# Wider steps in an attention drain, and the experts' output bias moved from TensorE to VectorE

**Trace summary.** One profiled execution on the slowest core, in us unless ns is written; L12 is line 12 of the kernel. 1 busy time (PEld: TensorE's weight loads), 2 busy tenths in 40 slices (PEclk: granted clock), 3 DMA queues, 4 the chain that ended last, 5 costly groups with the idle time before them and its releaser, 6 DMA issues.

```text
span 169.7 us, 3375 instructions; the slowest of 8 cores (167.8 to 169.7 us)
## 1 busy us (share of the span) xinstructions
PE 161.8 (95%) x1280; PEld 95.5 (56%) x1280; DVE 125.3 (74%) x274; ACT 107.1 (63%) x206; POOL 34.3 (20%) x53
## 2 busy tenths in 40 slices
PE   6799999999998999899998999999999999999993
PEld 2343545433443344334453335569999888997892
DVE  1886999999998999999899923385288594233534
ACT  3241757999999899996969997443434434533420
POOL 8714447766101941010000100000000000000000
PEclk9978999999999999999999999999999999999999
DMA  4450113404233221403120000000000000100001
GB/s 119 115 119 2 45 47 70 155 18 118 93 95 125 74 86 49 113 19 98 45 68 4 6 0 4 0 0 0 6 0 0 0 4 0 62 0 4 0 0 62
DMA packets 8242, 7.75 MB, mean 46 GB/s; under 512 B 1793, under 2 KB 6337, under 8 KB 8162
## 3 DMA queue, kind: packets, MB, share of 16 engines
q1 hardware_dynamic: 7744, 6.54, 13.6%
q0 software_dynamic: 192, 0.92, 2.1%
q10 hardware_dynamic: 290, 0.07, 0.2%
HBM read 4.12 MB, written 0.52 MB: 27 GB/s over the span
## 4 chain that ended last, share of the span: by engine, by line
PE 84%; DVE 8%; ACT 3%; DMA 2%; issue 1%; DVEq 0%
PE PS L700 18%; PE PS L679 16%; PE PS L834 16%; PE PS L723 5%; PE PS L725 4%; PE PS L724 4%; PE PS L664 4%; DVE rowmax L1028 3%; PE PS L653 3%; PE PS L730 2%; DMA x_in<-in_x 2%; PE PS L555 2%; PE PS L633 2%; ACT probs L904 2%; PE PS L550 1%; PE PS L561 1%
## 5 line engine op out<-in xcount | busy, mean ns | idle before, releaser
L1028 DVE TENSOR_REDUCE rowmax<-PS 128x2 f32<-128x1024 f32 x64 | 74.1, 1219 | 2.9 <-PE PS L664 2.4
L904 ACT ACTIVATE probs<-PS 128x512 f32<-128x512 f32 x128 | 67.8, 595 | 6.4 <-PE PS L679 5.4
L700 PE MATMUL PS<-probs,V 128*32 128x256 f32 x512 | 40.7, 391 | 1.7 <-ACT full L919 1.7
L679 PE MATMUL PS<-Qst,Kst 32*128 32x512 f32 x128 | 36.9, 495 | 0.2 <-DVE full L1036 0.2
L976 ACT ACTIVATE probs<-PS,b 128x512 f32<-128x512 f32 x28 | 19.2, 688 | 21.9 <-PE PS L725 21.5
L664 PE MATMUL PS<-Kst,Qst 32*128 32x512 f32 x128 | 32.0, 494 | 0.0
L1104 DVE SCALAR_TENSOR_TENSOR x_in<-PS,weight,x_in 128x128 f32<-128x128 f32 x56 | 15.8, 344 | 19.5 <-PE PS L834 19.4
L679 PEld LDWEIGHTS PS<-Qst,Kst 32*128 32x128 f32 x128 | 16.1, 181 | 23.5 <-issue 13.3
L834 PEld LDWEIGHTS PS<-w,probs 128*128 128x128 f32 x224 | 26.8, 192 | 1.0
L834 PE MATMUL PS<-w,probs 128*128 128x128 f32 x224 | 27.0, 275 | 0.0
L700 PEld LDWEIGHTS PS<-probs,V 128*32 128x32 f32 x512 | 10.3, 108 | 17.7 <-ACT probs L904 13.4
(11 more groups left out here) (115 smaller groups left out, 142.0 us busy)
## 6 DMA issues: line engine op xcount, KB each, us to landing
w<-in_w SPq DMA_DIRECT2D x2, 512.0 KB, 4.5
w<-in_w SPq DMA_DIRECT2D x4, 256.0 KB, 3.1
Kst<-whole_hi SPq DMA_DIRECT2D x14, 64.0 KB, 2.1
Qst<-whole_hi SPq DMA_DIRECT2D x14, 64.0 KB, 2.1
x_in<-in_x SPq DMA_DIRECT2D x2, 256.0 KB, 5.4
Kst<-whole_lo SPq DMA_DIRECT2D x7, 64.0 KB, 2.1
Qst<-whole_lo SPq DMA_DIRECT2D x7, 64.0 KB, 2.2
WT<-in_WT SPq DMA_DIRECT2D x1, 256.0 KB, 6.6
```

Of the source, the lines that this page charges most:

```text
L679: pe.matmul(st_bank(J * w + i), Kst[b][rows, g, q * P:(q + 1) * P], Qst[b][rows, g, :], start=True, stop=True).then_inc(st_ready, 1)
L700: last = pe.matmul(ctx_bank[32 * j:32 * j + 32, queries], values[:, at:at + 32], probs[:, w % PROBS_RING, j, queries], start=first, stop=l ...
L904: act.activation(probs[:, w % PROBS_RING, B_HEADS[i], :], st_bank(n), ACT.Exp)\
L1028: dve.reduce_max(rowmax[k % 2][:, 2 * p:2 * p + 2, q], PS[:, 2 * p:2 * p + 2, :], AX_X).then_inc(max_taken, 1)
```

**Starting point.**

- Time of the runs: 173.34, 174.4 and 189.76 us, median 174.4 us
- Profiled execution: 171.76 us; the slowest core's span is 169.7 us
- Busy over the span: PE 95%, VectorE 74%, ScalarE 63%, GpSimd 20%
- Chain that ended last: PE 84%, VectorE 8%, ScalarE 3%
- Granted TensorE clock: 0.99 to 1.0 of full speed on all cores
- VectorE idle before adding an expert (L1104): 19.5 us in 56 instructions, ended by PE L834
- ScalarE idle before the hidden layer's relu (L976): 21.9 us in 28 instructions, ended by PE L725

**Reference program.**

```python
x = x + attention(layernorm(x))        # x: (16, 512, 128) float32, 16 heads of 8, ALiBi slopes,
                                       # LoRA of rank 8 on q, k, v, o; it returns its input + rezero * out
xf = layernorm(x)                      # "x2" in the kernel: the turned, normalised residual
logits = xf @ gate_w + gate_b          # 8 experts
probs = softmax(logits)
gates, expert_idx = top_k(probs, 2)
h = relu(einsum('nc,ech->neh', xf, w1) + b1)          # hidden 256
expert_out = einsum('neh,ehc->nec', h, w2) + b2       # b2: (8, 128)
out = einsum('ne,nec->nc', weights, expert_out)       # weights: the two gates, zero elsewhere
x = x + out
```

**Change tried.** Three things. In the drain, the four turned scores of a step are issued together, into a ring of six banks instead of four fixed ones, and a weighing takes all 512 queries at once. The turned residual of sequence 0 moves one slot ahead, as does its gate product, and VectorE reads it from PSUM itself (rounded part, rest, and a plain copy for the gate) where ScalarE copied it first. The two products with b2 and the turns of the gate weights are gone; b2 is loaded into all 128 partitions, and VectorE adds each expert's share, weight times b2, to the residual: four shares of sequence 0 directly behind its gate weights, the others behind the addition of chosen experts.

```diff
-DRAIN_BANKS = (4, 5, 2, 3)
+DRAIN_BANKS = (0, 1, 4, 5, 2, 3)
+WHOLE_FROM = STEPS - LAG - 1
...
-             29: ["out0"], 35: ["x2_0"], 36: ["gate0"]}.get(t, [])
+             29: ["out0"], 34: ["x2_0"], 35: ["gate0"]}.get(t, [])
...
-SMALL_AFTER_OUT = {2: "ctx1_1", 3: "attn1", 4: "out1", 5: "wT0", 6: "x2_1", 7: "b2_0", 10: "wT1", 12: "b2_1"}
+SMALL_AFTER_OUT = {2: "ctx1_1", 3: "attn1", 4: "out1", 6: "x2_1"}
+
+
+SHARES_AHEAD = 4
+SHARES_AFTER = {3: [(0, 4)], 5: [(0, 5)], 6: [(0, 6), (0, 7)], 9: [(1, 0), (1, 1)], 10: [(1, 2)], 11: [(1, 3)], 12: [(1, 4)],
+                13: [(1, 5)], 14: [(1, 6)], 15: [(1, 7)]}
...
+                if k == B2_BEHIND:
+                    sp.dma_start(b2_all[:, :, :].rearrange("p e c -> p (e c)"), d["b2"].broadcast_to([P, E * C])).then_inc(b2_in, 16)
...
+            def weigh_whole(w):
+                weigh_queries(w, True, True, slice(0, S)).then_inc(probs_used, 2)
...
                 for side in range(2):
-                    if b_step:
...
-                        score_t(w, 2 * side)
-                        score_t(w, 2 * side + 1)
+                    if t <= STEPS:
+                        if b_step:
+                            score_t(w, 2 * side)
+                            score_t(w, 2 * side + 1)
+                    elif side == 0 and b_step:
+                        for i in range(J):
+                            score_t(w, i)
...
-                    if 0 <= unit < 2 * STEPS:
+                    if 0 <= unit < 2 * WHOLE_FROM:
                         weigh(unit // 2, unit % 2)
...
-                    if t == STEPS + LAG and side == 0:
-                        hidden(EARLY_IN_SLOT[t])
+                if t > STEPS:
+                    weigh_whole(w - 2)
...
+            def take_x2(b):
+
+                turned = small_of(f"x2_{b}")
+                dve.wait_ge(small_filled, small_before(f"x2_{b}") + 1)
+                dve.tensor_copy(x_hi[b], turned).then_inc(x_split, 1)
+                dve.wait_ge(x_split, 2 * b + 1)
+                dve.tensor_tensor(x_lo[b], turned, x_hi[b].bitcast(F32), ALU.subtract).then_inc(x_split, 1)
+                dve.tensor_copy(xnT[b][:, :], turned).then_inc(small_emptied, 1)
...
+            def add_share(b, e, to):
+
+                for q in range(QT):
+                    last = dve.scalar_tensor_tensor(out=to[:, q, :], in0=b2_all[:, e, :], scalar=weight[b][:, q, e:e + 1],
+                                                    in1=to[:, q, :], op0=ALU.mult, op1=ALU.add)
+                link(last)
+
+            def shares_of_x1(b):
+
+                dve.wait_ge(b2_in, 16)
+                dve.wait_ge(weight_ready, b + 1)
+                for e in range(SHARES_AHEAD):
+                    add_share(b, e, X1[b])
...
                 if t == 38:
                     gate_weights(0)
+                    shares_of_x1(0)
...
             for n in range(Y_LAG, EXPERTS + Y_LAG):
...
                 if n == 8:
-                    add_b2(0, n - Y_LAG - 1)
                     gate_weights(1)
-                if n == 13:
-                    add_b2(1, n - Y_LAG - 1)
                 add_expert(n - Y_LAG)
+                for b, e in SHARES_AFTER.get(n, ()):
+                    dve.wait_ge(weight_ready, b + 1)
+                    dve.wait_ge(y_added, n - Y_LAG + 1)
+                    add_share(b, e, X1[b] if n - Y_LAG < E * b else acc[b])
```

More of the change, by code:

```diff
@@ L82 @@
 PROBS_RING = 3
-W1_BEHIND, W2_BEHIND = (1, 2), (3, 4, 5, 6)
+W1_BEHIND, W2_BEHIND, B2_BEHIND = (1, 2), (3, 4, 5, 6), 7
 EXPERTS = B * E
@@ L235, in layer @@
         b1 = sb("b1", [P, E * FC])
-        b2 = sb("b2", [QT * E, S])
-        wT = [sb(f"wT{b}", [QT * E, P]) for b in range(B)]
+        b2_all = sb("b2_all", [P, E, C])
         gate_w = sb("gate_w", [P, E])
@@ L258, in layer @@
         w1_in, w2_in, gate_in, b_in = sem("w1_in"), sem("w2_in"), sem("gate_in"), sem("b_in")
+        b2_in = sem("b2_in")
         small_filled, small_emptied = sem("small_filled"), sem("small_emptied")
@@ L335, in st_bank, with drain_bank @@
         def st_bank(n):
-            return PS[:, DRAIN_BANKS[n % J] if in_drain(n) else ring_bank(n), :]
+            return PS[:, drain_bank(n) if in_drain(n) else ring_bank(n), :]
+        def drain_bank(n):
+            return DRAIN_BANKS[(n - J * (STEPS - LAG)) % len(DRAIN_BANKS)]
         def place_group(eng, k):
@@ L370, in _ @@
             sp.dma_start(b1[:, :], d["b1T"]).then_inc(b_in, 16)
-            sp.dma_start(b2[:, :], d["b2"]).then_inc(b_in, 16)
             place_group(sp, 1)
@@ L566, in pass_small @@
                 kind, _, rest = name.partition("_")
-                b = int(name[-1]) if kind in ("x2", "b2") else int(kind[-1])
+                b = int(name[-1]) if kind == "x2" else int(kind[-1])
                 small = small_of(name)
@@ L607, in pass_small @@
                     last = turn(small, xn[b], normalised, QT * (b + 1))
[L608 to L616, removed]
                 else:
@@ L669, in score_t @@
                 rows = head_rows(B_HEADS[i])
[L670 to L676, removed]
+                n = J * w + i
+                if not in_drain(n):
+                    ring_free(n)
+                elif in_drain(n - len(DRAIN_BANKS)):
+                    pe.wait_ge(probs_ready, n - len(DRAIN_BANKS) + 1)
+                elif drain_bank(n) < A_BANKS:
+                    pe.wait_ge(max_taken, 2 * STEPS - 1 + drain_bank(n) // 2)
                 else:
-                    pe.wait_ge(probs_ready, J * (w - 1) + i + 1)
+                    emptied(last_ring_tile(drain_bank(n)))
                 pe.matmul(st_bank(J * w + i), Kst[b][rows, g, q * P:(q + 1) * P], Qst[b][rows, g, :],
@@ L682, in weigh, with weigh_queries @@
             def weigh(w, half):
+                weigh_queries(w, half == 0, half == 1, slice(half * HALF, (half + 1) * HALF)).then_inc(probs_used, 1)
+            def weigh_whole(w):
+                weigh_queries(w, True, True, slice(0, S)).then_inc(probs_used, 2)
+            def weigh_queries(w, opens, closes, queries):
                 b, g, q = slot_of_step(w)
                 pe.wait_ge(probs_ready, J * (w + 1))
-                first = q == 0 and g % 2 == 0 and half == 0
-                last_one = q == QT - 1 and g % 2 == 1 and half == 1
-                if w % BSTEPS == 0 and half == 0:
+                first = q == 0 and g % 2 == 0 and opens
+                last_one = q == QT - 1 and g % 2 == 1 and closes
+                if w % BSTEPS == 0 and opens:
                     pe.wait_ge(v_placed, b + 1)
-                if w == 0 and half == 0:
+                if w == 0 and opens:
                     pe.wait_ge(small_emptied, small_before("v1") + 1)
@@ L694, in weigh @@
                     pe.wait_ge(ctx_copied, w // (2 * QT))
-                queries = slice(half * HALF, (half + 1) * HALF)
                 values = V32[b][:, q, :, :].rearrange("p h n -> p (h n)")
@@ L701, in weigh @@
                                      probs[:, w % PROBS_RING, j, queries], start=first, stop=last_one)
-                last.then_inc(probs_used, 1)
+                return last
             def hidden(n):
@@ L716, in hidden @@
                         pe.wait_ge(max_taken, 2 * STEPS)
-                        if m % H_BANKS in DRAIN_BANKS:
-                            pe.wait_ge(probs_ready, J * STEPS)
+                        last_tile = [n for n in range(J * (STEPS - LAG), J * STEPS) if drain_bank(n) == m % H_BANKS][-1]
+                        pe.wait_ge(probs_ready, last_tile + 1)
                     else:
@@ L781, in _ @@
                 names = small_in_slot(t)
-                for side in range(2):
-                    if b_step:
[L785 to L789, removed]
-                        score_t(w, 2 * side)
-                        score_t(w, 2 * side + 1)
+                if b_step and w % QT == 0:
+                    k = w // QT
+                    if k == 0:
+                        ring_free(0)
+                    pe.wait_ge(negmax_placed[k % 2], 32 * (k // 2 + 1))
+                for side in range(2):
+                    if t <= STEPS:
[5 more added lines that the diff above has]
+                            score_t(w, i)
                     if t < STEPS:
@@ L809, in _ @@
                         pass_small(name)
-                if t in EARLY_IN_SLOT and t != STEPS + LAG:
+                if t in EARLY_IN_SLOT:
                     hidden(EARLY_IN_SLOT[t])
@@ L861, in copy_small @@
                 act.activation(to, small_of(name), ACT.Copy).then_inc(small_emptied, 1)
-            def copy_weights_turned(b):
-                act.wait_ge(small_filled, small_before(f"wT{b}") + 1)
-                act.activation(wT[b][:, :], small_of(f"wT{b}")[0:QT * E, 0:P], ACT.Copy).then_inc(small_emptied, 1)
             def first_lo_rows(part):
@@ L934, in _ @@
                     copy_small("attn0", attnT)
-                if t == 36:
-                    copy_small("x2_0", xnT[0][:, :])
                 if b_step:
```

(19 more changed lines are left out.)

**Forecast.** The prediction took ScalarE and a DMA to limit the drain and TensorE the experts. Its terms, -0.8 - 2.7 + 4.0 + 1.0 + 0.5 = +2.0 us, gave 175.9 us, range 172.8 to 178.3.

**Outcome.** The kernel now needs 3.0% more time.

The changed kernel takes 179.12 us in the median, against 174.03 us for the kernel before on the same chip. The ratio is 1.0305, with a 95% interval of 1.0213 to 1.0397. The profiled execution took 178.12 us; the span of its slowest core, core 3, is 176.2 us.

What follows compares the result with a forecast made beforehand.

Steps and rivals of the forecast that it cites:

- The stall at the context's second turn: Before the scaling of the second batch's context: four shares on VectorE make TensorE wait for its bank, 4.0 us.
- The drain: Last score tiles: ScalarE loses a copy, but the gate's product waits for VectorE; a gain of 0.8 us.
- that DMA as a limit: In the drain, with four heads at once: ScalarE and, at 97.86 us, a DMA become the limit instead of TensorE.
- The products taken from TensorE: In the experts: two b2 products, the slow restart behind each and two turns of the weights go, saving 2.7 us.
- The late split of the second residual: At expert 8: VectorE stays behind after the stall, so this split comes about 1.0 us late.
- The last share ahead of the last additions: At the end of the experts: VectorE's last share delays the last two additions by 0.5 us.
- The strongest way to the other side: VectorE's shares cost less or hide and the drain gives its whole 1.4 us: about 172.5 us.

**Why the prediction was wrong.**

**The main cause.** The change makes the kernel slower because four of VectorE's shares of b2, 4.7 us of work in a row, stand in its program order ahead of the scaling of sequence 1's context. TensorE's next small product needs the bank that this scaling reads, and sits idle for 4.2 us; it then runs at half clock. With those four shares moved behind the second scaling and every share kept, the kernel was at 1.0128 of the kernel before (95% interval 1.0063 to 1.0192) instead of 1.0305 (1.0213 to 1.0397), and the stretch around the stall at 25.9 us instead of 30.2. With the four left out it was at 1.0005. With the b2 part of the change alone, in the old drain, it was at 1.0388; with the drain part alone at 0.9932.

**Where the prediction failed.** It forecast +2.0 us, to 175.9 us, no more than 178.3; the measured medians differ by 5.1 us (174.03 to 179.12). The direction was right. The step that failed is the price of the pauses that the change opens: the sum priced every term at full clock. It took the stall as 4.0 us and nothing more, and put half clock behind it, measured at 1.5 us, at nothing; and it took the drain as a gain of 0.8 us on every core, where most cores lost. In these stages of the trace before TensorE was busy throughout and its clock held on every core; the change itself opened the pauses. That the clock can fall in this kernel was to be seen in that trace, though: near its start it stood at 0.50 for some two microseconds on three of the eight cores.

Term by term:

- **The stall at the context's second turn: forecast 4.0 us, measured 4.2.** The way of counting it (both engines' remaining work up to the point where they meet) held.
- **Half clock behind that stall: not in the forecast, measured 1.5 us.** The products of the fourth hidden layer took 0.43 us each instead of 0.23. With TensorE given throw-away products during the same stall, the stretch from the third to the ninth hidden layer fell from 30.2 to 28.7 us on all eight cores. The ratio was 1.0205, which by the intervals can't be told from 1.0305. The Trainium skill, "TensorE: Matmul & The Clock Gate", Part 1, says that the throttled state is the default and that activity releases it, with 1.2 and 2.4 GHz as the two levels; these runs agree, with a granted clock of 0.5 behind the stall and 1.0 where it was filled.
- **The drain: forecast -0.8 us, measured +0.9 us on the median core and +2.4 us on the slowest.** The mechanism was right: with the drain part alone, seven cores took 16.7 us instead of 17.55, a gain of 0.85. Two things came on top. The wider steps let TensorE run ahead of a DMA's result, the rest of the maxima, and idle for 1.5 us, and 0.7 us more at the gate's product; the clock fell behind these pauses on most cores. The prediction named that DMA as a limit but put no price on a pause there. Of the eight cores of the changed kernel, two kept their clock and took 17.2 us, four took about 18.5 and two took 20.0. With both pauses filled, all eight took 17.1 to 17.2. And with the new b2 part that DMA is issued about 0.4 us later, which moves the drain from 16.7 to 17.1 us (17.55 to 17.95 in the old drain).
- **The products taken from TensorE: forecast -2.7 us; one half measured, -1.35.** It shows in the ninth to sixteenth hidden layer, 23.68 to 22.33 us. The other half, the same products for sequence 0, lies in the stretch of the stall and is taken as equal; it was not measured by itself.
- **The late split of the second residual: forecast 1.0 us, measured a wait of 1.4** and about 0.3 more: without the four leading shares that stretch took 24.3 us where 24.0 - 1.35 + 1.4 makes 24.05. The 0.3 fits an overlap that is lost at a wait: an expert's 16 output products take 1.95 us, but the next hidden layer, when nothing holds it, starts 1.70 us behind their start. The prediction put this wait down to VectorE staying behind after the stall; but it was 1.4 us without the four leading shares and without the stall too. Four further shares of sequence 0 stand ahead of that split, three of them on the chain that ends at this wait from 137.4 us on; leaving those out was not tried.
- **The last share ahead of the last additions: forecast 0.5 us, measured 0.6.**

The sum of the slowest core: drain 2.4, the stretch of the stall 6.1, the saved product -1.3, the tail 0.6. Of these 7.8 us, half clock is 1.5 behind the stall and 2.8 in the drain (20.0 against 17.2), and the later DMA 0.4. What is left, 3.1 us, is the forecast's +2.0 with waits and a tail 0.7 us longer and about 0.4 us that the lost overlap and rounding would account for. The half that was not measured, 1.35 us, is in this sum as forecast. The profiled cores enter the drain up to 1.3 us apart, so the spans differ by 6.5.

The strongest way to the other side that the prediction named, shares that cost less or hide, did not happen: a share of four operations took 1.15 us, as estimated from the like operation on PSUM. Nor did the drain give the 1.4 us named there: alone it gave 0.85.

**What to carry to other kernels.**

When work moves from a saturated engine to one with idle time, its total matters less than its place in that engine's order: look for the next result that the saturated engine needs from there, and put the work behind it. Here the same 16 shares cost 1.7% less time when four of them moved behind three other steps. And when a change opens a pause in a TensorE that ran without one, price the work behind the pause at half clock too; a stretch in which TensorE was busy before says nothing about its clock once the pause is there.

**What the runs showed of the hardware.**

- **Behind pauses of 1.5 and 0.7 us the clock fell in the drain, but not on every core.** Two cores of eight kept it with the same program and the same pauses; the granted clock in two-microsecond windows was 1.0 throughout on core 1. On core 3 it was down twice:

```profile
98.00:100.00 2.00, 2.00 (x10) 0.35 (x3) 0.00 (x0) 1.94 (x4) 0.00 (x0) 0.50 0.63 145
100.00:102.00 2.00, 2.00 (x16) 0.71 (x14) 1.25 (x2) 0.85 (x2) 0.00 (x0) 0.88 0.02 8
102.00:104.00 2.00, 1.32 (x16) 1.19 (x12) 0.85 (x3) 1.21 (x3) 0.00 (x0) 0.97 0.00 0
104.00:106.00 2.00, 2.00 (x12) 0.21 (x10) 0.46 (x3) 1.47 (x4) 0.00 (x0) 0.50 0.00 0
```

- **It can also fall with hardly a pause.** With the b2 part alone, in the old drain, core 4 ran at half clock for several microseconds (drain 21.03 us, clock 0.84 over it), though the longest pause of TensorE in the drain before it was 0.46 us. Seven cores of that run and all eight of the kernel before did not do so in their drains. Near the start of the kernel before it fell to 0.50 on cores 1, 5 and 6, on core 1 with no pause over 0.25 us in the 3 us before; four projection products (L633) took 2.90 us there and 1.53 on core 0, whose clock held. Core 1 from 10 to 12 us:

```profile
10.00:12.00 2.00, 2.00 (x4) 0.67 (x2) 1.15 (x9) 0.41 (x1) 0.41 (x3) 0.50 0.26 80
```

Cores 5 and 6 also end last (169.5 and 169.7 us, the others 167.8 to 169.0), so the slowest core of the kernel before is one that lost time at its start, and not in a stage that the change touches. Why the clock fell on these cores stays open.
- **The DMA that places the rest of the maxima was issued about 0.4 us later** with the new b2 load, although that load stands behind it in the queue: between the end of GpSimd's subtraction and the issue lie 0.10 us in the kernel before (96.04 to 96.14) and 0.45 us in the changed one (94.78 to 95.23). The cause stays open.
